# Other program orders and another use of the PSUM banks in a software-pipelined pair of cross-attention layers

## What was changed

The five orders and the table of banks are replaced. No step is added, removed or altered, the deepest lag stays 4 turns, and every wait follows from the new tables. Some words only move from the head of a cycle to the tail of the one before (`1q0/2` of ACT becomes `1q0/1` at the end, and PE's `0t2/1` becomes `0t2/0`).

```diff
--- before.py
+++ after.py
@@ -128,21 +128,21 @@
 
 ORDER = {
     "pe": """
-        0t2/1 0a0/1 1s0/2 0a1/1 1s1/2 0a2/1 1i/2 1a2/3 1u3/3 1m/2 1u4/3 1t0/2 0q0/0 1n0/3 1n1/3 0q1/0 1p/4 1u0/2 1n2/3
-        1n3/3 0s0/0 1n4/3 1a0/2 0s1/0 1u1/2 1t1/2 1o0/4 1o1/4 1y/3 1t2/2 0m/0 0o0/1 0o1/1 0t0/0 1u2/2 1a1/2 0t1/0
-        1q0/1 1q1/1""",
+        0a0/1 1s0/2 0a1/1 1s1/2 0a2/1 1i/2 1a2/3 1u3/3 1m/2 1u4/3 1t0/2 0q0/0 1n0/3 1n1/3 0q1/0 1p/4 1u0/2 1n2/3 1n3/3
+        0s0/0 1a0/2 1n4/3 0s1/0 1u1/2 1t1/2 1o0/4 1o1/4 1t2/2 0m/0 0o0/1 0o1/1 0t0/0 1y/3 1u2/2 1a1/2 0t1/0 1q0/1
+        1q1/1 0t2/0""",
     "act": """
-        1q0/2 1q1/2 0t4/1 0a0/1 1h4/3 0a1/1 0a2/1 1i/2 1a2/3 1m/2 1t0/2 1h0/2 1t1/2 0q0/0 1h1/2 0q1/0 0r/1 1g/4 1n/3
-        1r/3 1a0/2 0g/1 1t2/2 1t3/2 1h2/2 0m/0 1t4/2 1h3/2 0t0/0 0t1/0 1a1/2 1f/3 0t2/0 0t3/0""",
+        1q1/2 0t4/1 0a0/1 1h4/3 0a1/1 0a2/1 1a2/3 1i/2 1m/2 1t0/2 1h0/2 1t1/2 0q0/0 1h1/2 0q1/0 1g/4 1r/3 1n/3 1a0/2
+        0r/0 0g/1 1t2/2 1t3/2 1h2/2 0m/0 1t4/2 1h3/2 0t0/0 0t1/0 1a1/2 1f/3 0t2/0 0t3/0 1q0/1""",
     "dve": """
-        1ql0/2 1tw0/2 1ql1/2 1s0/2 1s1/2 1s2/2 1s3/2 1tw1/2 1w3/3 0d/1 1w4/3 0ql0/0 1p/4 0ql1/0 1w0/2 0s0/0 0s1/0
-        0s2/0 0s3/0 1d/3 0tw0/0 1w1/2 1o0/4 0tw1/0 1o1/4 1y0/3 1y1/3 1y2/3 1y3/3 1y4/3 1y5/3 1y6/3 0o0/1 0o1/1 1y7/3
-        1y8/3 1y9/3 1y10/3 1y11/3 1y12/3 1y13/3 1y14/3 1w2/2 1y15/3 1y16/3 1y17/3 1y18/3""",
+        1ql1/2 1tw0/2 1s0/2 1s1/2 1s2/2 1s3/2 1tw1/2 1w3/3 0d/1 1w4/3 0ql0/0 1p/4 0ql1/0 1w0/2 0s0/0 0s1/0 0s2/0 0s3/0
+        0tw0/0 1w1/2 1o0/4 1o1/4 1d/3 0tw1/0 1y0/3 1y1/3 1y2/3 1y3/3 1y4/3 1y5/3 0o0/1 1y6/3 0o1/1 1y7/3 1y8/3 1y9/3
+        1y10/3 1y11/3 1y12/3 1y13/3 1y14/3 1w2/2 1y15/3 1y16/3 1y17/3 1y18/3 1ql0/1""",
     "pool": """
-        1at/4 0xh/0 0xl/0 1b4/3 1b0/2 1c/2 1b1/2 1al/4 0at/1 0al/1 1b2/2 1xh/1 1xl/1 1b3/2 1vb/3 1kb/1""",
+        1at/4 0xh/0 0xl/0 1b4/3 1b0/2 1c/2 1b1/2 1al/4 0at/1 1kb/1 0al/1 1b2/2 1vb/3 1xh/1 1xl/1 1b3/2""",
     "sp": """
-        0x/0 1c/2 1ps/4 0k/0 0ds/1 1pl/4 1v/2 0rw/1 1sl/3 1ds/3 0rl/1 0sh/1 1ns/3 1d/3 1nl/3 1vi/2 1g/1 1st/4 1k/1
-        1rw/3 1rl/3 0v/0 1ss/2 1sh/3""",
+        0x/0 1ps/4 0k/0 1g/2 0v/0 0ds/1 1pl/4 1v/2 0rw/1 0sh/1 0rl/1 1d/3 1ns/3 1sl/3 1ds/3 1nl/3 1st/4 1rw/3 1k/1
+        1rl/3 1ss/2 1sh/3 1vi/1 1c/0""",
 }
 
 FIRST = {}
@@ -150,14 +150,14 @@
 LAST = {}
 
 USES = [
-    "1s0 1s2 1u3 0q0 0s1 1u1 1t4 1a1 1q0",
-    "0t4 1s0 1s2 1u3 0q1 0s1 1u1 1t4 0t1 0t3",
-    "0t4 1s1 1a2 1t0 1n 0s2 1t2 1t4 0t1 0t3",
-    "0t4 1s1 1i 1t0 1u0 0s2 1t2 1t4 0t0 0t2",
-    "0t4 0a2 1u4 1u0 1t3 0t0 0t2",
-    "0a1 1u4 1p 1a0 1t3 0o0 1u2",
-    "1s3 1m 1t1 1p 0s0 0s3 1o0 0m 0o1 1u2 1q1",
-    "0a0 1s3 1t1 1p 0s0 0s3 1o1 1y",
+    "1s2 1u3 0q0 0s1 1u1 1t4 1a1 1q0",
+    "0a0 1s2 1u3 0q1 0s1 1u1 1t4 0t0 0t2",
+    "1s1 1a2 1m 1t0 1n 1t2 1t4 0t0 0t2 1q1",
+    "1s1 1i 1t0 1u0 0s2 1t2 1t4 0t1 0t3 0t4",
+    "1s0 0a2 1t1 1u0 0s2 1t3 0t1 0t3 0t4",
+    "1s0 1s3 1t1 1p 1a0 1t3 0o0 1u2 0t4",
+    "1s3 1u4 1p 0s0 0s3 1o0 0m 0o1 1u2 0t4",
+    "0a1 1u4 1p 0s0 0s3 1o1 1y",
 ]
 
 def step_of(word):
```

## What the kernel has to compute

```python
# x (64, 256, 320), ctx (64, 77, 512), mask (256,); 20 heads of 16
# layer 0: text tokens 0..76 (the 77-token context has no image tokens left over for it)
q, k, v = heads(x @ Wq.T), heads(text @ Wk.T), heads(text @ Wv.T)
x = merge(softmax(q k^T / 4) v) @ Wo.T + bo + x
# layer 1: 73 text tokens, 4 image tokens
q = heads(x @ W_q); k_t, v_t = heads(text @ W_k), heads(text @ W_v)
p = softmax(q k_t^T / 4);  text_out = p v_t
qsem = l2norm(p @ text_ehs)                       # 512 wide, per head
sem  = qsem . l2norm(ip_ehs)
probs_ip = softmax(q k_ip^T / 4 + 0.5 * sem) * mask
out = (text_out + probs_ip v_ip) @ W_out + b_out + x
```

## Where the time went without the edit

| | |
|---|---|
| median of 3 runs | 2363.0 us (2359.95 to 2370.69) |
| profiled execution | 2361.01 us, span 2359.2 us |
| PE busy | 2195.6 us (93%) |
| DVE busy | 1847.1 us (78%) |
| ACT busy | 1722.0 us (73%) |
| POOL busy | 1595.4 us (68%) |
| DMA, queue of the program | 337920 packets, 305.36 MB, 45.6% of 16 engines |

### One profiled run, no edit

One profiled execution on the slowest core, in us unless ns is written; L12 is line 12 of the kernel. 1 busy time (PEld: TensorE's weight loads), 2 busy tenths in 40 slices (PEclk: granted clock), 3 DMA queues, 4 the chain that ended last, 5 costly groups with the idle time before them and its releaser, 6 DMA issues.

```text
span 2359.2 us, 86688 instructions
## 1 busy us (share of the span) xinstructions
PE 2195.6 (93%) x32824; PEld 1391.5 (59%) x32824; DVE 1847.1 (78%) x3709; ACT 1722.0 (73%) x2732; POOL 1595.4 (68%) x1056
## 2 busy tenths in 40 slices
PE   7999967999999999999999999999999999999984
PEld 5777744555555555555555555555555555555542
DVE  6856644788888888888888888888888888888874
ACT  4323325888888888888888888888888888888862
POOL 4221224777777777777777777777777777777763
PEclk9999988999999999999999999999999999999997
DMA  8877642444444444444444444444444444444431
GB/s 278 259 235 210 204 128 64 113 119 122 120 120 117 122 124 121 118 124 124 123 122 123 116 122 119 124 124 116 121 123 117 118 124 119 119 124 123 122 88 58
DMA packets 338309, 310.66 MB, mean 132 GB/s; under 512 B 180224, under 2 KB 281856, under 8 KB 337920
## 3 DMA queue, kind: packets, MB, share of 16 engines
q1 hardware_dynamic: 337920, 305.36, 45.6%
HBM read 164.66 MB, written 105.98 MB: 115 GB/s over the span
## 4 chain that ended last, share of the span: by engine, by line
PE 49%; ACT 12%; issue 10%; DMA 5%; DVE 5%; SPq 3%; POOL 2%; DVEq 0%; ACTq 0%; POOLq 0%
PE psum L1014 16%; PE psum L1118 6%; PE psum L1079 6%; ACT ef L1212 6%; PE psum L1130 6%; PE psum L1100 5%; PE psum L1017 3%; PE psum L1083 2%; ACT ust L1220 2%; DMA r_dram<-rd 2%; PE psum L1038 2%; SPq L940 2%; ACT res L1182 2%; DMA ust<-ust 1%; PE psum L1156 1%
## 5 line engine op out<-in xcount | busy, mean ns | idle before, releaser
L1446 POOL TENSOR_TENSOR e<-ef,eh 73x1024 f32<-73x1024 f32 x320 | 682.7, 2134 | 182.6 <-ACT eh L1227 100.1
L1212 ACT ACTIVATE ef<-psum 73x1024 f32<-73x1024 f32 (+1 forms) x640 | 629.7, 1014 | 172.4 <-PE psum L1083 167.6
L1274 DVE TENSOR_REDUCE mneg<-psum 128x8 f16<-128x616 f32 (+3 forms) x512 | 450.0, 931 | 46.2 <-PE psum L1038 41.5
L1302 DVE TENSOR_TENSOR e<-psum,e 73x1024 f32<-73x1024 f32 x320 | 387.0, 1209 | 94.1 <-POOL e L1446 87.1
L1100 PE MATMUL psum<-ef,values 128*32 128x256 f32 x5120 | 359.6, 386 | 9.6 <-issue 6.3
L1118 PE MATMUL psum<-eh,gram 128*73 128x512 f16 x1280 | 339.3, 388 | 9.7 <-ACT eh L1227 2.3
L1408 POOL TENSOR_TENSOR ust<-ust,rb 128x768 f32<-128x768 f32 x128 | 232.4, 1815 | 169.8 <-DMA ust<-ust 169.3
L1227 ACT ACTIVATE eh<-ef 73x1024 f16<-73x1024 f32 x320 | 336.7, 1052 | 7.7 <-POOL e L1446 0.4
L1413 POOL TENSOR_TENSOR al<-ust,ah 128x768 f16<-128x768 f32 x128 | 210.7, 1646 | 82.0 <-ACT ah L1252 82.0
L1220 ACT ACTIVATE ust<-psum 128x512 f32<-128x512 f32 x384 | 229.1, 597 | 40.4 <-PE psum L1100 31.9
L1079 PE MATMUL psum<-q_low,keys 32*73 32x256 f16 (+3 forms) x3072 | 207.2, 266 | 53.5 <-ACT ust L1220 33.7
(11 more groups left out here) (188 smaller groups left out, 4818.5 us busy)
## 6 DMA issues: line engine op xcount, KB each, us to landing
rb<-r_dram SPq DMA_DIRECT2D x128, 384.0 KB, 4.0
keys<-k_dram SPq DMA_DIRECT2D x128, 231.0 KB, 3.3
values<-v_dram SPq DMA_DIRECT2D x128, 192.5 KB
ust<-ust SPq DMA_DIRECT2D x512, 48.0 KB, 2.9
v_dram<-vst SPq DMA_DIRECT2D x64, 320.0 KB
out<-outt SPq DMA_DIRECT2D x64, 320.0 KB, 2.3
k_dram<-kst SPq DMA_DIRECT2D x32, 616.0 KB, 3.9
x<-in_x SPq DMA_DIRECT2D x32, 384.0 KB, 3.6
```

The lines of the kernel that those rows point to most:

```text
L1212: act.activation(ef[l][0:m, unit_heads(n), :].rearrange("t h s -> t (h s)"), src, ACT.Exp, scale=SM).then_inc(s_exp[l], 1)
L1274: dve.tensor_reduce(dst, o, AX_X, ALU.max, negate=True).then_inc(s_max[l], 1)
L1302: dve.tensor_tensor(rest, banks(l, f"u{k}", 2)[0:m, :, :], rest, ALU.mult).then_inc(s_wr, 1)
L1446: pool.tensor_tensor(e2[0:m, k, :, :], ef[1][0:m, unit_heads(k), :], eh[0:m, unit_heads(k), :], ALU.subtract).then_inc(s_e2, 1)
```

## Measured

About level: a run takes 0.44% less time than it did.

The new kernel took 2353.16 us (median of six runs, 2352.16 to 2353.59), the kernel before 2364.68 us in the same set of runs (2359.95 to 2370.69). The ratio is 0.9956, with a 95% interval of 0.9943 to 0.9969: faster by 0.44%. The spread of the repeated times also shrank, from 10.7 to 1.4 us. The two profiled executions took 2361.01 and 2353.19 us; the traces therefore show 7.8 us of the 11.5 us between the medians.

A forecast was written before the change was run, and what follows sets the result against it. PE was taken as the bound, busy 287.89 of 300 us. Removing the whole wait for ScalarE's copy, 64 x 0.48 = 31 us, would give 2332 us; 18 us counted as gained gave 2345 us, range 2322 to 2370.

The forecast's parts named there:

- The largest wait and its end: Turned scores of layer 1 (1t1) wait for ScalarE's copy 1a0, 4.8 us in ten turns; 0r moved behind it, up to 31 us.
- by others of about the same age: Table of banks: new banks replace readers by others of about the same age; no gain or loss was put on it.
- Nearly half of it given back at VectorE: Of 31 us, 18 us gained; the rest given back at VectorE or from layer 0's exponentials to the next queries.
- Transfers moved end no wait of PE: SP's order of transfers: the moved ones end no wait of TensorE before and should end none after; no gain counted.
- The waits of the scores for q_low: TensorE's scores wait for q_low, 0.16 us a turn; expected to stay, as 1q0 and 1q1 follow ScalarE's exponentials as before.
- The strongest case against: On ScalarE a transfer or 1g comes late; a new wait of 0.7 us a turn replaces 0.48, about 2377 us.

## Review

### Why the time fell by 0.44%, and where the prediction was right and wrong

**The main cause.** Two waits of TensorE were removed, one of each turn and one of 14 turns in 58, and nearly as much was given back at two other places. Ahead of the second group of turned scores (1t1) PE no longer waits for a copy by ScalarE: 0.31 us a turn less. Ahead of the first attend step of layer 0 it no longer waits for the values to land: 0.18 us a turn less on average. It now waits 0.16 us more for VectorE's maxima ahead of the output projection, and 0.22 us more ahead of the scores 1s1. What limits the gain to 0.44% is above all this last one, and it is not that data come later: the maxima that 1s1 needs come 0.97 us after the step ahead of it began, as before, but 1s1 now starts 0.26 us after them in place of 0.05. Their wait stands first of four in TensorE's queue, and the three others, long fulfilled, are worked off behind it. With nothing but the order of these four waits turned round, the kernel took 2338.4 us where the new kernel had taken 2353.2, and the ratio to the kernel before was 0.9911 in place of 0.9956 (in another set of runs).

**The forecast of 2345 us, faster, range 2322 to 2370.** The time was 2353.16 us, inside the range and on the forecast side. The gain was 11.5 us where 18 were forecast, and the fall of 0.44% lies just inside the band of 0.5% that was given a chance of 0.26. That it came so close is partly luck. The prediction had 18 us from one wait; that wait gave a net 0.15 us a turn, about 10 us, the values gave about 11 us that it had put at nothing, and the order of the waits ahead of 1s1, which it did not see, took about 14 us back.

**The largest wait and its end: right in size, wrong in its reason.** The prediction said that the wait of 1t1 for ScalarE's copy, about 0.5 us a turn, would go because the residual of layer 0 moved behind that copy. The wait did go. But with that one move on the old kernel the wait stayed at 30.7 us in the window where it had been 31.1, and the time was 1.0015 of before. ScalarE stood idle instead, 0.70 us a turn at the half-precision copy 1g and 0.67 us, where it had been 0.29, ahead of the norms, an operation that waits for TensorE; the other residual, 1r, still lay between the norms and the copy. With 1r put ahead of the norms as well, the wait for the copy went. That was the other exchange of two words in ScalarE's order, which the prediction passed over; that exchange alone was not run.

**Banks "by others of about the same age": wrong, twice.** The prediction took the new table of banks to change nothing in the waits. Both moves on ScalarE with the old banks made the kernel 1.11% slower, since norms read later held up the scores that fill the same bank, 0.68 us a turn; the new kernel with the old table was 1.04% slower than before. So the table is what makes the new order of ScalarE possible. In the old orders the same table cost 0.49%, since it put the wait for the maxima first of the four ahead of 1s1, where the old table had it last of three. Orders and banks are one change here; the parts cannot be added.

**Nearly half of it given back at VectorE: right as a mechanism.** The prediction counted 18 of 31 us as gained and the rest as passing to VectorE's maxima or to the chain from the exponentials to the next queries. The profile after names them ahead of 1t1 (12.0 us in 56 waits). The output projection behind it starts only 0.15 us earlier where 1t1 starts 0.31 us earlier, as it waits for the last of the four maxima (3.69 us together, ended at 1269.78 us; the projection began at 1269.84 us). So about 10 us were gained there, not 18.

**"Transfers moved end no wait of PE": wrong.** The prediction put the moved transfers at nothing; this was its plainest miss. In the old order the load of layer 0's values was issued at 1310.98 us, and TensorE asked for it 2.4 us later. In 14 of 58 turns the values landed too late, by up to 1.63 us beyond the usual; together 9.4 us. The list of waits had shown it, as twelve waits of the attend line put down to "issue" (5.5 us) and two to an exponential (2.9 us), neither of them the true releaser; the prediction had looked at ten turns, in which two such waits, 2.2 us together, stood under these names. That load moved early, on the old kernel alone, gave 0.9972. Whether it is also why the spread of the repeated times fell from 10.7 to 1.4 us is not shown: with the load moved early alone, ten runs still lay within 7.3 us.

**The waits of the scores for q_low: stayed, as predicted.** The prediction expected 0.16 us a turn to remain there: 9.0 us for VectorE before, 10.8 us for an exponential after, in the same place.

**The strongest case against: its first half came true and did no harm.** The prediction feared that ScalarE would wait at the half-precision copy 1g, now right behind the queries, and hold up TensorE. ScalarE did wait there, 40.6 us in 59 waits or 0.69 us a turn. But the 1.29 us of the residual had been taken out ahead of it, and ScalarE still stood idle about 0.35 us ahead of the copy that frees the bank of 1t1 (20.0 us in 57 waits), so that copy was not held up.

**Two instructions ahead of 1s1.** The Trainium skill, page "Perfetto Trace Analysis", section "Identifying Dependency Chains", says that instructions which wait for several engines may have extra semaphore instructions put ahead of them. The trace agrees: 1s1 has two such instructions ahead of its weight load, and from the first of them to the weight load 0.28 us passed once the last-fulfilled wait came first.

### What to carry to other kernels

Where an instruction waits for several semaphores, let the one that is fulfilled last be the last that its queue meets; the others then pass while earlier work runs. Before an operation is moved away from in front of a late one, look for the next thing that the engine will wait for: time gained ahead of a wait is lost in it, and work should rather be put into that idle time. An order and the table of buffers that goes with it have to be tried together, and a wait that is rare but long, above all one put down to nothing visible, is to be looked up over the whole run and at the semaphore itself. A table of buffers can also set the order in which an instruction meets its waits; here that alone was worth 0.21 us a turn.

### What the runs showed of the hardware that was not expected

- Waits that have been fulfilled long ago are not free on TensorE's queue when they stand behind one that has just been fulfilled. A pair in one semaphore instruction began 0.20 us after it and the weight load another 0.075 us later; hidden behind running matmuls the same instructions cost nothing, and PE's step was 0.21 us shorter.
- The kernel before took medians from 2355.3 to 2366.7 us in four sets of runs, on the same program, the last three sets on three different chips; what made the difference is not known. The six times of the new kernel lay within 1.4 us, but the other kernels with the early load of the values had spreads of 3.7 to 7.9 us, so that the load is what narrows them is not shown.
